# One pool of eight PSUM banks, second products two and a half units behind, transpositions two units ahead, in a macaron block with routed experts

**Trace summary.** One profiled execution on the slowest core, in us unless ns is written; L12 is line 12 of the kernel. 1 busy time (PEld: TensorE's weight loads), 2 busy tenths in 40 slices (PEclk: granted clock), 3 DMA queues, 4 the chain that ended last, 5 costly groups with the idle time before them and its releaser, 6 DMA issues.

```text
span 885.7 us, 12500 instructions
## 1 busy us (share of the span) xinstructions
PE 622.9 (70%) x3579; PEld 529.4 (60%) x3579; DVE 261.8 (30%) x982; ACT 332.6 (38%) x835; POOL 262.4 (30%) x291
## 2 busy tenths in 40 slices
PE   2748788899577898856588238998965227797940
PEld 1637778888466676544366237686865227697840
DVE  2522400010345532164947001251405000013222
ACT  4233243555245553116455103337341103354410
POOL 2165056201553001623003750000001745503264
PEclk9988899999788999867879759999977659999985
DMA  8911124444332231100000122222110123444313
GB/s 293 308 48 39 61 90 138 131 132 155 103 109 82 75 114 33 48 19 24 0 1 17 53 86 72 90 72 69 63 57 30 53 81 115 125 151 137 93 48 83
DMA packets 82001, 77.48 MB, mean 87 GB/s; under 512 B 10144, under 2 KB 64016, under 8 KB 81936
## 3 DMA queue, kind: packets, MB, share of 16 engines
q1 hardware_dynamic: 73384, 59.86, 21.0%
q0 software_dynamic: 8192, 16.79, 6.6%
q10 hardware_dynamic: 360, 0.03, 0.0%
HBM read 26.71 MB, written 25.82 MB: 59 GB/s over the span
## 4 chain that ended last, share of the span: by engine, by line
PE 39%; issue 29%; DVE 10%; another core or an unknown queue 8%; ACT 4%; POOL 4%; DMA 3%; SPq 1%; DVEq 1%; ACTq 0%; POOLq 0%
PE Y L1005 18%; PE HA L991 6%; PE HB L991 5%; POOL G L547 4%; ACT hf L596 2%; PE TX L973 2%; DMA xin<-sorted_x_dram 2%; PE Z L1034 2%; ACT XN L604 1%; PE Z L1101 1%; DVE yo L746 1%; DVE x_tok L868 1%; PE Z L1013 1%; PE Z L1139 1%
## 5 line engine op out<-in xcount | busy, mean ns | idle before, releaser
L1005 PE MATMUL Y<-W,hf 128*128 (+1 forms) x1760 | 258.6, 307 | 69.6 <-DVE yo L746 40.4
L1005 PEld LDWEIGHTS Y<-W,hf 128*128 128x128 f32 x1760 | 245.1, 219 | 96.0 <-issue 90.6
L532 POOL DMA_INDIRECT sorted_x_dram<-XN,posI x128 | 124.1, 969 | 322.6 <-DVE posI L838 156.2
L547 POOL DMA_INDIRECT G<-sorted_y_dram,posI x128 | 121.5, 949 | 246.2 <-DMA sorted_y_dram<-yo 102.2
L596 ACT ACTIVATE hf<-HA,colv 128x256 f32<-128x256 f32 (+1 forms) x248 | 98.1, 446 | 165.6 <-PE HA L991 100.6
L746 DVE TENSOR_TENSOR yo<-Y,b2bc 128x256 f32<-128x256 f32 (+1 forms) x92 | 35.4, 384 | 308.5 <-PE Y L1005 221.1
L582 ACT ACTIVATE xb<-TX 128x256 f32<-128x256 f32 (+1 forms) x92 | 32.4, 352 | 242.4 <-PE TX L973 168.5
L596 ACT ACTIVATE hf<-HB,colv 128x256 f32<-128x256 f32 (+1 forms) x248 | 98.2, 449 | 16.4 <-issue 6.5
L991 PE MATMUL HA<-xb,w1r 128*128 128x256 f32 (+1 forms) x368 | 87.7, 363 | 4.8 <-ACT hf L596 4.6
L991 PE MATMUL HB<-xb,w1r 128*128 128x256 f32 (+1 forms) x368 | 85.5, 356 | 0.3 <-issue 0.3
L973 PE MATMUL TX<-ident,xin 128*128 128x128 f32 x156 | 35.2, 295 | 66.3 <-DMA xin<-sorted_x_dram 66.3
(11 more groups left out here) (160 smaller groups left out, 553.1 us busy)
## 6 DMA issues: line engine op xcount, KB each, us to landing
w1r<-W SPq DMA_DIRECT2D x92, 256.0 KB
xin<-sorted_x_dram SPq DMA_DIRECT2D x64, 128.0 KB
sorted_y_dram<-yo SPq DMA_DIRECT2D x64, 128.0 KB
sorted_x_dram<-gel SPq DMA_DIRECT2D x2, 2496.0 KB, 11.0
W<-in_L_ffn_w_dram SPq DMA_DIRECT2D x16, 256.0 KB, 6.1
x_tok<-in_L_attn_x_dram SPq DMA_DIRECT2D x8, 256.0 KB, 5.7
sorted_x_dram<-XN,posI POOLq DMA_INDIRECT x128
G<-sorted_y_dram,posI POOLq DMA_INDIRECT x128
```

The source lines that it names most:

```text
L532: pool.indirect_dma_start(xs_dram[h][:, :], rows_of(k, i), XN[:, i, :], None).then_inc(s_sc[h], 16)
L547: pool.indirect_dma_start(G[:, j % 3, k, s, :], None, ys_dram[h][:, :], rows_of(k, HALF_S * h + SUB * t + s)).then_inc(s_ga[t], 16)
L1005: ins = MM(Y[:, s * P:(s + 1) * P], hf[:, u.m % 2, c, s * P:(s + 1) * P], W[:, e, 1, c * P:(c + 1) * P], start=c == 0, stop=c == HC - 1)
```

**Starting point.**

- median time: 888.18 us (three runs, 887.86 to 889.61)
- profiled execution: 887.4 us, its span 885.7 us
- TensorE busy, matmuls: 622.9 us, 70% of the span
- ScalarE busy: 332.6 us, 38%
- GpSimd busy: 262.4 us, 30%
- VectorE busy: 261.8 us, 30%
- granted TensorE clock, mean: 0.859 of full speed
- busiest DMA queue: 21.0% of 16 engines

**Computes.**

```python
def _L0_ffn_ref(x, gate_w, gate_b, w1, b1, w2, b2, ws1, bs1, ws2, bs2):      # E=8 experts, K=2, HID=512
    logits = xf @ gate_w + gate_b
    top_w, top_i = jax.lax.top_k(logits, K)
    gw = jax.nn.softmax(top_w, axis=-1)
    combine = (gw[:, :, None] * jax.nn.one_hot(top_i, E)).sum(axis=1)
    for e in range(E):
        h = jax.nn.gelu(xf @ w1[e] + b1[e], approximate=False)
        out = out + combine[:, e:e + 1] * (h @ w2[e] + b2[e])
    shared = jax.nn.gelu(xf @ ws1 + bs1, approximate=False) @ ws2 + bs2
    return out + shared

def _L0_attn_ref(x, ...):
    h = _layernorm(x, ln1_g, ln1_b)
    xc = silu(_depthwise_conv1d(_linear(h, w1_w, w1_b), conv_w))
    x_ssm = _ssm(xc, A, Bm, Cm)            # h = h @ A.T + xt @ B.T; y = h @ C.T
    x = _linear(x_ssm * silu(_linear(h, v1_w, v1_b)), w2_w, w2_b) + x
    h = _layernorm(x, ln2_g, ln2_b)
    return _linear(gelu(_linear(h, ff1_w, ff1_b)), ff2_w, ff2_b) + x

x = x + 0.5 * _L0_ffn_ref(_layernorm(x), ...)
x = x + _L0_attn_ref(_layernorm(x), ...)
x = x + 0.5 * _L0_ffn_ref(_layernorm(x), ...)
```

**Patch.** All eight banks form one pool. A function walks through the list of steps and gives each fill the bank whose reader comes earliest in the list; waits on the banks' own pairs of semaphores take the place of the unit semaphores. The second product (DN) of a unit stands five ticks behind its first (UP) instead of three, and the rows of a routed unit are transposed (X) two units ahead instead of one. There are four buffers instead of three for loaded rows and first weights, three instead of two for transposed rows and for the GELU's output. The pause is 26 ticks instead of 20, and all aux steps from the first attention step on stand six to eight ticks later.

```diff
@@ -16,6 +16,7 @@
 EPS = 1e-5
 NEG = -3.0e38
 CH = 16
+NI, NXB, NW, NH = 4, 3, 4, 3
 RSQRT_SEED = float(0x5F3759DF)
 NEWTON = 3
 
@@ -72,7 +73,7 @@
 NSQ = 9
 UNIT = main_order()
 ROUTED = [u for u in UNIT if u.routed]
-PAUSE_AT, PAUSE = 62, 20
+PAUSE_AT, PAUSE = 62, 26
 
 
 GROUP = 4
@@ -154,36 +155,47 @@
     put(32, "WT", 2)
     for l in range(1, NSQ):
         put(32 + 2 * l, "PW", l)
-    mix(0, [76, 82, 88, 94])
-    scan(0, 107)
-    gate(0, 120)
-    feed(0, 129)
-    prepare(1, 0, 136)
-    mix(1, [128, 134, 140, 146])
-    scan(1, 159)
-    gate(1, 172)
-    feed(1, 181)
-    prepare(1, 1, 188)
-    for t, s in enumerate([238, 243, 248, 253]):
+    mix(0, [82, 88, 94, 100])
+    scan(0, 113)
+    gate(0, 126)
+    feed(0, 135)
+    prepare(1, 0, 142)
+    mix(1, [134, 140, 146, 152])
+    scan(1, 165)
+    gate(1, 178)
+    feed(1, 187)
+    prepare(1, 1, 194)
+    for t, s in enumerate([246, 251, 256, 261]):
         put(s, "CB", 1, t)
         put(s + 2, "OUT", t)
     return aux
 
 
+TICK = {2 * u.m + (PAUSE if u.m >= PAUSE_AT else 0): u for u in UNIT}
+
+
+def entry(m):
+
+    return m < len(UNIT) and UNIT[m].routed and not UNIT[m - 1].routed
+
+
 def plan():
 
     aux = aux_order()
-    tick = {2 * u.m + (PAUSE if u.m >= PAUSE_AT else 0): u for u in UNIT}
-    steps = []
-    for s in range(min(min(aux), 0), max(max(aux), max(tick)) + 4):
+    tick = TICK
+    steps = [("ROW",)]
+    for s in range(min(min(aux), 0), max(max(aux), max(tick)) + 6):
         if s in tick:
             u = tick[s]
-            after = [("X", u.m + 1)] if u.m + 1 < len(UNIT) and UNIT[u.m + 1].routed else []
-            entry = bool(after) and not u.routed
-            steps += [("UP", u.m)] + after if entry else after + [("UP", u.m)]
+            if entry(u.m + 1):
+                steps += [("UP", u.m), ("X", u.m + 1), ("X", u.m + 2)]
+            else:
+                if u.routed and u.m + 2 < len(UNIT) and UNIT[u.m + 2].routed:
+                    steps.append(("X", u.m + 2))
+                steps.append(("UP", u.m))
         steps += aux.get(s, [])
-        if s - 3 in tick:
-            steps.append(("DN", tick[s - 3].m))
+        if s - 5 in tick:
+            steps.append(("DN", tick[s - 5].m))
     for k in range(HALF_T, 2 * HALF_T):
         steps += [("CB", 1, k), ("OUT", k)]
     return steps
@@ -193,12 +205,26 @@
 MOMENTS = {step[1:]: n + 1 for n, step in enumerate(p for p in PLAN if p[0] == "CH")}
 
 
-FILLS = {"PT": 1, "GT": 1, "CN": 1, "WT": 1, "PW": 1, "T": 1, "WV": 2, "BM": 1, "SW": 1, "CMM": 1, "OW": 1, "T2": 1,
-         "FF1": 2, "FF2": 1}
-FILL = {}
-for step in PLAN:
-    for part in range(FILLS.get(step[0], 0)):
-        FILL[step + (part,)] = (len(FILL) % 4, len(FILL) // 4)
+BANKS = 8
+FILLS = {"ROW": ("ROW",), "X": ("X",), "UP": ("UP", "UP"), "DN": ("DN",), "PT": ("PTC",), "GT": ("R1",), "CN": ("R2",), "WT": ("WT",), "PW": ("PW",), "T": ("HT",),
+         "WV": ("X1", "VZ"), "BM": ("UE",), "SW": ("SD",), "CMM": ("GM",), "OW": ("RD",), "T2": ("HT2",),
+         "FF1": ("GE", "GE"), "FF2": ("XD",)}
+
+
+def banks():
+
+    at = {step: n for n, step in enumerate(PLAN)}
+    read, count, out = [-1] * BANKS, [0] * BANKS, {}
+    for n, step in enumerate(PLAN):
+        for part, reader in enumerate(FILLS.get(step[0], ())):
+            b = min(range(BANKS), key=lambda b: read[b])
+            assert read[b] <= n
+            out[step + (part,)] = (b, count[b])
+            read[b], count[b] = at[(reader,) + step[1:]] + part / 2, count[b] + 1
+    return out
+
+
+FILL = banks()
 
 
 def macaron_kernel(nc, x, w1_w, w1_b, v1_w, v1_b, w2_w, w2_b, conv_w, A, Bm, Cm, ln1_g, ln1_b, ln2_g, ln2_b,
...
@@ -298,8 +324,7 @@
         stage = G[:, :, :, :, :].rearrange("p a k s d -> p (a k s) d")
         zrow = gel[:, :, :, :].rearrange("p a c t -> p (a c t)")[:, 0:13 * D]
 
-        HA, HB, Y, TX = (ctx.enter_context(nc.psum_tensor(n, [P, TW], F32)) for n in ("HA", "HB", "Y", "TX"))
-        Z = [ctx.enter_context(nc.psum_tensor(f"Z{b}", [P, TW], F32)) for b in range(4)]
+        Z = [ctx.enter_context(nc.psum_tensor(f"Z{b}", [P, TW], F32)) for b in range(BANKS)]
 
         def col(name, k=0):
             return colv[:, cols[name] + k:cols[name] + k + 1]
...
@@ -458,18 +474,25 @@
                 if u.r == 0:
                     sp.wait_ge(s_wex, 16 * 2 * E)
                 e = sp.value_load(eid[0:1, 2 * u.f + u.h, u.q:u.q + 1], min_val=0, max_val=E)
-                if u.r >= 3:
-                    sp.wait_ge(s_up, 2 * ROUTED[u.r - 3].m + 2)
-                sp.dma_start(w1r[:, u.r % 3], W[:, e, 0]).then_inc(s_w1[u.r % 3], 16)
+                if u.r >= NW:
+                    filled(sp, "UP", ROUTED[u.r - NW].m, 1)
+                sp.dma_start(w1r[:, u.r % NW], W[:, e, 0]).then_inc(s_w1[u.r % NW], 16)
+
+            def lead(u):
+
+                first = u.m
+                while first and UNIT[first - 1].routed:
+                    first -= 1
+                return max(u.m - 3, first - 1)
 
             given = taken = 0
             for name, *key in PLAN:
                 if name == "UP":
                     m = key[0]
-                    while taken < len(ROUTED) and ROUTED[taken].m <= m + 2:
+                    while taken < len(ROUTED) and ROUTED[taken].m <= m + 3:
                         w1_in(ROUTED[taken])
                         taken += 1
-                    while given < len(ROUTED) and ROUTED[given].m <= m + 3:
+                    while given < len(ROUTED) and lead(ROUTED[given]) <= m:
                         rows_in(ROUTED[given])
                         given += 1
                 elif name == "DN" and UNIT[key[0]].routed:
...
@@ -571,32 +594,36 @@
         def _(act):
             for dst, src in early:
                 act.dma_start(dst, src).then_inc(s_ld, 16)
-            act.wait_ge(s_rowT, 1)
-            nc.scalar.activation(colv[:, 0:n_rows], TX[:, 0:n_rows], ACT.Copy).then_inc(s_colv, 1)
-            nc.scalar.activation(colv[:, n_rows:n_rows + 1], TX[:, cols["v1_b"]:cols["v1_b"] + 1], ACT.Copy,
-                                 scale=0.5).then_inc(s_colv, 1)
+            filled(act, "ROW", 0)
+            rowT = bank("ROW", 0)
+            nc.scalar.activation(colv[:, 0:n_rows], rowT[:, 0:n_rows], ACT.Copy).then_inc(s_colv, 1)
+            nc.scalar.activation(colv[:, n_rows:n_rows + 1], rowT[:, cols["v1_b"]:cols["v1_b"] + 1], ACT.Copy,
+                                 scale=0.5).then_inc(free("ROW", 0), 1)
 
             def copy_x(u):
-                since(act, s_up, 2 * (u.m - 2) + 2 if u.r >= 2 else 0)
-                act.wait_ge(s_tx, u.r + 1)
-                nc.scalar.activation(xb[:, u.r % 2, 0:u.w], TX[:, 0:u.w], ACT.Copy).then_inc(s_xb, 1)
+                if u.r >= NXB:
+                    filled(act, "UP", ROUTED[u.r - NXB].m, 1)
+                filled(act, "X", u.m, 0)
+                nc.scalar.activation(xb[:, u.r % NXB, 0:u.w], bank("X", u.m, 0)[:, 0:u.w], ACT.Copy
+                                     ).then_inc(free("X", u.m, 0), 1)
 
             def gelu(u):
-                since(act, s_y, u.m - 1)
+                if u.m >= NH:
+                    filled(act, "DN", u.m - NH, 0)
                 if u.m == 0:
-                    act.wait_ge(s_colv, 2)
+                    act.wait_ge(s_colv, 1)
                 if first_routed(u):
                     act.wait_ge(s_eid, 2 * u.f + u.h + 1)
                 e = act.value_load(eid[0:1, 2 * u.f + u.h, u.q:u.q + 1], min_val=0, max_val=E) if u.routed else None
                 for c in range(HC):
                     if c % 2 == 0:
-                        act.wait_ge(s_up, 2 * u.m + c // 2 + 1)
+                        filled(act, "UP", u.m, c // 2)
                     bias = colv[:, bass.ds(e * HC + (cols["b1"] + c), 1)] if u.routed else col("b1", c)
                     o = (c % 2) * 2 * P
-                    ins = nc.scalar.activation(hf[:, u.m % 2, c, 0:u.w], (HA, HB)[c // 2][:, o:o + u.w], ACT.Gelu,
-                                               bias=bias)
+                    ins = nc.scalar.activation(hf[:, u.m % NH, c, 0:u.w], bank("UP", u.m, c // 2)[:, o:o + u.w],
+                                               ACT.Gelu, bias=bias)
                     if c % 2:
-                        ins.then_inc(s_gelu, 1)
+                        ins.then_inc(free("UP", u.m, c // 2), 1)
 
             def normalise(dst, src, k, which, done):
                 for s in range(SUB):
...
@@ -742,15 +769,15 @@
                     if u.r == 0:
                         dve.wait_ge(s_b2s, 1)
                     since(dve, s_yo[u.r % 3], 16 * (u.r // 3))
-                    dve.wait_ge(s_y, u.m + 1)
+                    filled(dve, "DN", u.m, 0)
                     TT(yo[:, u.r % 3, 0:u.nb], y, b2bc[:, bass.ds(e, 1), :].to_broadcast([P, u.nb, D]), ALU.add
-                       ).then_inc(s_ev, 1)
+                       ).then_inc(free("DN", u.m, 0), 1)
                 else:
```

(74 more changed lines are left out.)

**Outcome.** The edit cost 6.1% of the run time.

The changed kernel takes 941.80 us against 888.02 us of the kernel before (medians of 8 runs each), a ratio of 1.0607 with a 95% interval of 1.0579 to 1.0636. The profiled execution takes 939.02 us, its span is 937.3 us.

What follows compares the result with a forecast made beforehand. The prediction took TensorE to bound the kernel in the runs of expert units, with little idle time but for stalls. 32 us gained less 12 us of costs made 20 us less: 868 us, range 852 to 886 us.

Steps and rivals of the forecast that it cites:

- TensorE would ride over the stalls of the other engines: Before second products in the routed expert units: TensorE goes one unit further before needing ScalarE or VectorE, 32 us gained.
- its 40 us: Stall waits before second products: 34 + 6 us absorbed, of which 32 taken because some only moves to the next wait.
- One unit more of lead on the transpositions: In routed units: one more transposition TensorE can do during a stall, part of about 2.4 us for each stall.
- the 2.4 us per stall: Work TensorE can do ahead at each stall: one more first product (2 x 1.03 us) and one more transposition.
- the two late entries: Entries into expert units where scattered rows come late: 66.3 us of TensorE waits, most in two pieces.
- Longer pause and last store: Three units taken from beside the scan, and last expert unit stored later ahead of last gather: 5 us lost, unpriced estimate.
- One second product more behind each late entry: Transpositions stand before three second products instead of two; one more falls behind at half clock: 2 x 3.5 = 7 us lost.
- The strongest way to the other side: Stalls stop TensorE too, or shared banks wait for slow VectorE routing steps; nothing absorbed, 12 us stay: 900 us; slower 0.11.

**Why the prediction was wrong.**

The prediction was 868 us, 20 us faster; the kernel got 53.8 us slower, 941.8 us.

The main cause is that the rows of a routed unit are transposed one unit earlier while SyncE asks for them no earlier. A fourth buffer for rows was added, but the request still goes out three units ahead of the first product. In one unit of the steady state rows were used 6.1 us after their request in the kernel before, 2.4 us after in the changed one, and over the whole span TensorE stood for rows 38 times instead of 8, 154.6 instead of 66.3 us. With the request moved one unit ahead, a change of one number, the changed kernel took 893.9 us, level with the kernel before (ratio 1.002), so 5.9 points, about 52 us, hang on it; with the transpositions put back instead it took 892.5 us (0.999); and the kernel before with nothing but the earlier transposition took 927.2 us (1.042).

Point by point:

- **TensorE would ride over the stalls of the other engines: right, and its size too large.** The waits of second products for VectorE or for no shown cause fell from 67.4 to 13.3 us. The forecast credited this with 32 us. With the requests mended and the pause put back, the kernel took 878.5 us, 1.5% or some 13 to 15 us less than before. In that kernel the waits with no shown releaser before first products are 12.3 us, against under 1 us in the kernel before, and the wait for the gate's product on VectorE is 22.3 us, against 5.1 us. So much of the waiting seems to have moved, for which the forecast took off only 8 of its 40 us.
- **One unit more of lead on the transpositions: counted as a gain, and it was the loss.** This is the step that failed. The prediction took the transposition, some 0.3 of the 2.4 us per stall, as work that TensorE could do ahead, and read the waits for loaded rows as a matter of the two late entries alone. It never asked when the rows of the transposition that moved are requested. The trace of before had most of the answer: 6.1 us from request to use and a unit every 4.2 us leave 1.9 us, and in the changed kernel TensorE had to wait until 2.4 us behind a request. The Trainium skill, "DMA: Bandwidth & Descriptors", section "Anatomy of one DMA — SWDGE (gpsimd) path", gives about 2.0 us of fixed cost for a DMA on GpSimd's path; these are SyncE's, and the trace shows a like size, the 2.4 us from the start of a request to the use of its rows, the moving of the data included.
- **Longer pause and last store: 5 us allowed, 13 to 17 us measured for the pause.** Three comparisons agree: the kernel before with the pause of 26 ticks alone 1.9% slower, the changed kernel with the old ticks 1.4 points faster, and 15.3 us (893.9 against 878.5 us) between the two with mended requests. The forecast had no row for this price. In the run with the pause alone the stretch grew by 14.2 us (141.9 against 127.7), with two waits of TensorE for the scan, 13.7 and 7.1 us, that end where VectorE goes on after standing still; that these stalls are all of it was not shown. What the later last store costs was not measured by itself.
- **One second product more behind each late entry, 7 us: not seen.** The stretch that holds the first late entry of the second stage took 201.9 us against 202.3. The stretch with the other one took 150.6 us against 154.4 with the requests mended.
- **The strongest way to the other side named the wrong rival.** It had the stalls stop TensorE as well, or shared banks make it wait, at 900 us. The banks cost nothing that shows: with the eight-bank pool and late second products in place, the kernel is as fast as before or faster. The stalls did reach TensorE, but by a way that the forecast did not have, through the requests: in one of them VectorE stood still for 9.2 us, the store that needs its result held up the next request for rows, and TensorE stood for these rows for 7.0 us.

By ratio, in parts of 888 us: deeper pipeline with its pool -13 us, longer pause +15 us, late rows +52 us, together +54 us. These are steps from the changed kernel down by one edit at a time, so they add up by the way they are made. Taken alone on the kernel before, earlier transpositions (+36.4 us) and the longer pause (+15.3 us) make 51.7 us of the 53.8; late rows cost less there than the 52 us of the changed kernel. The likely reason, which no run shows by itself, is that in the changed kernel they also take away what riding over the stalls gives.

**What to carry to other kernels.**

When a step that reads loaded data is moved earlier, move the request for that data by as much; another buffer alone only makes room for it. Before such a change, read from the trace the time from request to use and subtract the distance by which the use moves: what is left must exceed the time that a load takes to land. Look also at what stands ahead of the request on its own engine (here a store that waits for a finished unit), since in a fixed order it sets the moment of the request as well as the list of steps does; how much the store alone costs here was not measured.

**What the runs showed of the hardware.**

VectorE and ScalarE stand still at times with no release that the profile shows, and the long stalls lie beside GpSimd's unbroken chains of indirect DMAs. In the changed kernel with rows asked for a unit earlier and the pause back at 20 ticks, GpSimd issued a gather every 1.25 us from 339.76 on, the last of the chain at 368.49, and VectorE, idle since 348.6, went on at 373.83 after 25.18 us:

```profile
368.49 0.94 POOL L570 DMA_INDIRECT G<-sorted_y_dram,posI  x1 [0.30 <-issue]
...
373.83 0.42 DVE L780 SCALAR_TENSOR_TENSOR x_tok<-Z,x_tok 128x256 f32<-128x256 f32 x1 [25.18 <-remote]
```

In the kernel before, such a stall at 747 us ended for ScalarE, VectorE and GpSimd within about 0.7 us of one another, after GpSimd itself had paused for 2.6 us. In the first of these two kernels the stretch with the pause is still 135.0 us long, against 127.7 us before, and TensorE has one wait of 22.3 us there, for the gate's product on VectorE, behind the stall shown. The Trainium skill, "Runtime: NRT & Kernel Launch", section "Instruction fetch mechanics", says that engines fetch their instructions in blocks while they run and that the cost of a block's end is mostly hidden. The trace does not bear out that these two stalls are such fetches: the profile's instruction queues have 65 packets in the whole span, and none between 343 and 391 us in the one kernel or between 738 and 748 us in the kernel before. What holds VectorE and ScalarE up stays open; no run left out or spread GpSimd's DMAs.
